# Level 1's attention with score products of 32 rows, its feed-forward normalised by ACT, and earlier steps of the S4D kernel

## The edit

It has five parts.

1. *S4D's first steps in level 0's attention.* ACT makes exp(log_dt) after tile 0, DVE the inverse after tile 2 and the angle after tile 14, POOL the 14 steps of the decay after tile 2 (behind its L679) and one halving (two operations) in each of tiles 4 to 9, ACT the two sines at its end. Their small tiles are held over both stages.
2. *Level 0's feed-forward begins in another order on DVE*, shown below. PE waits for each quantized weight where it is first used. The temporary of the quantization is a part of `g[1]`.
3. *Level 1's attention.* The keys are no longer masked: PE multiplies 32 rows (one head) at a time into four PSUM banks. The probabilities are turned as 64x64 pieces into both halves of the partitions, ACT copies them into the two diagonal blocks of AT, and one product of 128 rows weighs the values. The values are one product for both batches. The film context of tile t−2 is made inside tile t, behind round 1; film and modulation lag three tiles.
4. *Level 1's own feed-forward.* ACT normalises. b2 and the output bias are spread over the partitions by PE (three products of one row, copied by ACT); POOL adds b2 to the text and the output bias to x. PE has no bias products per tile. DVE subtracts the mean and multiplies the gain behind each store, tile by tile.
5. *Output norm.* DVE multiplies with the reciprocal deviation and adds x, tile by tile, then takes 16 statistics and 16 aggregates. PE and POOL have nothing in it.

The diff cut to its core, in this order: level 0's attention (DVE, then POOL behind `with_bias`); level 0's feed-forward (DVE); level 1's attention (PE's scores, turned probabilities and c, then DVE's film context); its feed-forward (PE's bias product, POOL's two additions, DVE's centring behind the store); the output norm (DVE).

```diff
+                    if t == 2:
+                        s4d.inverse_on_vector(dve)
+                    if t == NT - 2:
+                        s4d.angle_on_vector(dve)
...
+                    if t == 2:
+                        s4d.decay_on_gpsimd(pool)
+                    if 4 <= t < 4 + s4d.HALVINGS:
+                        s4d.halving_on_gpsimd(pool, 1)
...
+                on_dve_rstd(dve)
+                norm.on_vector(dve)
                 dve.wait_ge(wsum_done, 1)
...
+                quantized_weights(0, "w1T", wq1[:])
                 quantized(0)
+                quantized_weights(1, "w2T", wq2[:].rearrange("p k n -> p (k n)"))
+                dve.wait_ge(pads_ready, 1)
                 hidden(0)
...
-                    pe.wait_ge(kspread_ready, 2 * t + 2)
                     for b in range(2):
-                        last = pe.matmul(p_scores[b * S:(b + 1) * S, :, :], qT[:, b * S:(b + 1) * S], kspread[:, b, :, :],
-                                         start=True, stop=True)
+                        of = slice(b * S, (b + 1) * S)
+                        for h in range(H):
+                            rows = slice(h * DH, (h + 1) * DH)
+                            last = pe.matmul(p_scores[of, h, :], qT[rows, of], kT[rows, of], start=True, stop=True)
...
                     for h in range(H):
-                        last = pe.matmul(p_at[:], probs[:, h, :], core.ident[:], start=(h == 0), stop=(h == H - 1))
+                        for b in range(2):
+                            of = slice(b * S, (b + 1) * S)
+                            last = pe.matmul(p_at[of, :], probs[of, h, :], core.ident[of, of], start=(h == 0), stop=(h == H - 1),
+                                             skip_group_check=True)
...
-                    for b in range(2):
-                        last = pe.matmul(p_c[:, b * S:(b + 1) * S], v[:, b, :], AT[:, b * S:(b + 1) * S], start=True, stop=True)
-                    last.then_inc(c_done, 1)
+                    pe.matmul(p_c[:], v[:], AT[:], start=True, stop=True).then_inc(c_done, 1)
...
+                        if r == 1 and has(t, -2):
+                            film_context(t - 2)
                     last.then_inc(taken_ready, 1)
-                    if has(t, -1):
-                        film_context(t - 1)
...
-                        last = pe.matmul(p_y[:, i, :], core.ones_row[:], core.row("l1_b2"), start=False, stop=True)
...
+                    pool.tensor_tensor(text.data[:, at, :], text.data[:, at, :], wide(inner[:].unsqueeze(1), [P, TC, D]), ALU.add)
+                    pool.tensor_tensor(core.x[:, at, :], core.x[:, at, :], wide(bias[:].unsqueeze(1), [P, TC, D]), ALU.add)
...
+                    for t in range(c * TC, (c + 1) * TC):
+                        dve.scalar_tensor_tensor(text.data[:, t, :], text.data[:, t, :], text.mv[:, t, 0:1], gain[:],
+                                                 ALU.subtract, ALU.mult).then_inc(centered, 1)
...
+                for t in range(NT):
+                    dve.scalar_tensor_tensor(core.x[:, t, :], text.data[:, t, :], text.rstd[:, t:t + 1], core.x[:, t, :],
+                                             ALU.mult, ALU.add).then_inc(stored, 1)
```

More of the change, by code:

```diff
@@ L762, in on_gpsimd, with halving_on_gpsimd, ts, tt @@
         tt(v["em1"], v["em1"], v["t1"], ALU.mult)
-        for _ in range(self.HALVINGS):
+        self.pool_done = st.n
+    def halving_on_gpsimd(self, pool, times):
+        v = self.v
+        st = Steps(pool, self.pool_steps, self.pool_done)
+        def ts(out, a, s1, s2, op0, op1=ALU.bypass):
+            st.done(pool.tensor_scalar(out, a, s1, s2, op0, op1))
+        def tt(out, x, y, op):
+            st.done(pool.tensor_tensor(out, x, y, op))
+        for _ in range(times):
             ts(v["t1"], v["em1"], 2.0, None, ALU.add)
             tt(v["em1"], v["em1"], v["t1"], ALU.mult)
+        self.pool_done += st.n
+    def on_gpsimd(self, pool):
+        v, w, NS = self.v, self.w, self.NS
+        qre, qim, pa, pb, kernel = self.qre, self.qim, self.pa, self.pb, self.core.kernel
+        st = Steps(pool, self.pool_steps, self.pool_done)
+        def ts(out, a, s1, s2, op0, op1=ALU.bypass):
+            st.done(pool.tensor_scalar(out, a, s1, s2, op0, op1))
+        def tt(out, x, y, op):
+            st.done(pool.tensor_tensor(out, x, y, op))
         pool.wait_ge(self.sines_ready, 2)
@@ L1212, in _ @@
                 tiles(pe, body)
+                film.on_tensor(pe, p_film, NT - 3)
                 values(NT - 1)
@@ L1296, in queries, with weighing @@
                     act.copy(qT[:], p_front[:, 2, :]).then_inc(qT_ready, 1)
-                def values(t):
-                    act.wait_ge(v_done, t + 1)
-                    act.copy(v[:], p_v[:]).then_inc(v_ready, 1)
-                def mean_probs(t):
+                def weighing(t):
                     act.wait_ge(A_turned, t + 1)
-                    act.copy(AT[:], p_at[:]).then_inc(AT_ready, 1)
+                    if t == 0:
+                        act.wait_ge(AT_blank, 1)
+                    for b in range(2):
+                        of = slice(b * S, (b + 1) * S)
+                        last = act.copy(AT[of, of], p_at[of, :])
+                    last.then_inc(AT_ready, 1)
+                    act.copy(v[:], p_v).then_inc(v_ready, 1)
                 def body(t):
@@ L1599, in _ @@
                 pool.wait_ge(moe.drawn, 4)
+                pool.wait_ge(rows_ready, 3)
+                for c in range(NC):
+                    at = slice(c * TC, (c + 1) * TC)
+                    pool.wait_ge(norm.xn_ready, c + 1)
+                    pool.tensor_tensor(text.data[:, at, :], text.data[:, at, :], wide(inner[:].unsqueeze(1), [P, TC, D]), ALU.add)\
+                        .then_inc(inner_added, 1)
+                    pool.tensor_tensor(core.x[:, at, :], core.x[:, at, :], wide(bias[:].unsqueeze(1), [P, TC, D]), ALU.add)\
+                        .then_inc(offset_added, 1)
+                pool.wait_ge(inner_added, NC)
+                pool.wait_ge(offset_added, NC)
             @block.tensor
```

255 lines of the change are left out of this document (117 added, 138 removed).

## The program it belongs to

```
x = x + L0_xattn(x)   x = x + L0_ffn(x)   # 16 heads; ternary weights, int8 activations, a conv of 3 taps, silu
x = x + L1_xattn(x)   x = x + L1_ffn(x)   # below; 8 experts, 2 for each token
x = x + L2_xattn(x)   x = x + L2_ffn(x)
x = x + L3_xattn(x)   x = x + L3_ffn(x)
```

```
Q = (x_text @ Wq) in 4 heads of 32;  K = (x_vision @ Wk) in 4 heads of 32
scores = Q K^T / sqrt(32), -inf where masked
attn   = softmax over the 32 largest of each row, 0 elsewhere;  attn_mean = mean over the heads
c_t    = (attn_mean @ (x_vision @ Wv)) * text_mask
x = layernorm(x_text, g_norm_in, b_norm_in), scaled and shifted by c_t @ W_film_in + b_film_in
y = s4d(x): causal convolution with a kernel K[d, l] made of exp(dt * A) powers, + x * D_skip
y scaled and shifted by c_t @ W_film_out + b_film_out;  xt = x_text + y
h = gelu(layernorm(xt, g_ffn, b_ffn) @ W1 + b1) @ W2 + b2;  xt = xt + h
return layernorm(xt, g_norm_out, b_norm_out)
```

## Baseline

| | us |
|---|---|
| median of 3 runs (1196.5 to 1196.58) | 1196.51 |
| profiled execution, its own time | 1195.89 |
| its span (first to last instruction) | 1194.2 |
| level 0's attention | 12.4 to 111.6 |
| level 0's feed-forward | 112.5 to 221.2 |
| level 1's attention | 222.1 to 395.3 |
| level 1's convolution | 396.25 to 443.8 |
| level 1's own feed-forward | 444.8 to 500.2 |
| level 1's output norm | 501.2 to 524.0 |
| all that follows | 525 to 1194.2 |

### One profiled run, no edit

One profiled execution on the slowest core, in us unless ns is written; L12 is line 12 of the kernel. 1 busy time (PEld: TensorE's weight loads), 2 busy tenths in 40 slices (PEclk: granted clock), 3 DMA queues, 4 the chain that ended last, 5 costly groups with the idle time before them and its releaser, 6 DMA issues. The chain is left out here.

```text
span 1194.2 us, 21152 instructions
## 1 busy us (share of the span) xinstructions
PE 785.8 (66%) x7623; PEld 576.9 (48%) x7633; DVE 755.2 (63%) x2348; ACT 405.2 (34%) x755; POOL 397.9 (33%) x517
## 2 busy tenths in 40 slices
PE   4884587467776868634489916545899999932232
PEld 2653343345554765432279804423578778720111
DVE  4997486686777144555558765675536556558985
ACT  3896531322222203212123222133344444422221
POOL 3444899143344210024624400000012122113553
PEclk9998798555555658855589955766979999975555
DMA  8400000011000005001164320000000000000000
GB/s 294 167 2 2 0 1 1 16 54 56 20 1 1 2 1 88 1 0 52 47 200 159 129 77 1 1 1 0 1 2 2 2 3 2 2 1 0 10 9 18
DMA packets 23418, 42.53 MB, mean 36 GB/s; under 512 B 2658, under 2 KB 13507, under 8 KB 22580
## 3 DMA queue, kind: packets, MB, share of 16 engines
q1 hardware_dynamic: 21044, 36.50, 9.4%
q0 software_dynamic: 2272, 4.69, 1.2%
HBM read 22.56 MB, written 8.40 MB: 26 GB/s over the span
## 5 line engine op out<-in xcount | busy, mean ns | idle before, releaser
L3002 POOL TENSOR_TENSOR l3x_probs<-l3x_E,l3x_inv 128x1024 f32<-128x1024 f32 x16 | 30.9, 1934 | 103.2 <-DVE l3x_inv L3041 103.2
L362 ACT ACT_TABLE_LOAD x9 | 11.5, 1283 | 144.2 <-PEq L151 144.2
L3027 DVE TENSOR_REDUCE l3x_top<-l3x_p_s 128x8 f32<-128x512 f32 x32 | 20.6, 686 | 59.5 <-PE l3x_p_s L2873 59.5
L2016 POOL DMA_INDIRECT moe_replies<-l1gb_inbox x39 | 38.6, 990 | 57.4 <-DVE l1gb_inbox L2151 52.9
L2105 ACT ACTIVATE l1gb_hidden<-l1gb_hidden 128x512 f32<-128x512 f32 x39 | 24.6, 630 | 72.1 <-DVE l1gb_hidden L2137 67.6
L2062 PE MATMUL l1gb_p_h<-l1gb_xT,l1gb_w_now 128*128 128x128 f32 x312 | 44.6, 288 | 6.3 <-issue 4.7
L673 POOL TENSOR_TENSOR l0x_kspread<-l0x_kT,l0x_groupmask 128x512 f32<-128x512 f32 x32 | 32.7, 1044 | 47.5 <-ACT l0x_kT L600 47.5
L917 PE MATMUL l0f_p_h<-l0f_hpad,l0f_taps 128*128 128x512 f32 x96 | 47.0, 639 | 0.0
L3364 PE MATMUL l3fb_p_h<-identity_bf,l3fb_hq 128*128 128x128 bf16 x64 | 8.3, 311 | 55.6 <-DVE l3fb_hq L3302 55.6
L2062 PEld LDWEIGHTS l1gb_p_h<-l1gb_xT,l1gb_w_now 128*128 128x128 f32 x312 | 39.5, 198 | 10.4 <-issue 8.9
L1171 PE MATMUL l1a_p_scores<-l1a_kspread,l1a_qT 128*64 128x256 f32 x64 | 17.5, 638 | 38.5 <-POOL l1a_kspread L1344 38.1
(11 more groups left out here) (658 smaller groups left out, 2533.6 us busy)
## 6 DMA issues: line engine op xcount, KB each, us to landing
l1gb_w_now<-params_l1w SPq DMA_DIRECT2D x39, 256.0 KB, 2.3
params_l1w<-in_l1w SPq DMA_DIRECT2D x2, 2048.0 KB, 12.0
l_toeplitz<-s4d_lags SPq DMA_DIRECT2D x64, 64.0 KB
moe_slots<-l1f_blank SPq DMA_DIRECT2D x1, 2535.0 KB, 16.1
l1gb_inbox<-moe_slots SPq DMA_DIRECT2D x9, 260.0 KB, 5.1
params_l3x<-in_l3x SPq DMA_DIRECT2D x1, 2048.0 KB, 22.6
l1g_rows<-moe_replies SPq DMA_DIRECT2D x8, 256.0 KB, 5.1
params_l2x<-in_l2x SPq DMA_DIRECT2D x1, 1028.5 KB, 16.0
```

Of the source, the lines that this page charges most:

```text
L2016: pool.indirect_dma_start(moe.replies[:, :], bass.IndirectOffsetOnAxis(inbox[:, j, D:D + 1].bitcast(I32), 0), outbox[:, j, :], None).then_ ...
L3002: pool.tensor_tensor(Pn[:], E[:], wide(inv[:].rearrange("p a j -> p j a").unsqueeze(3), [P, J, 2, S]), ALU.mult)\
```

## Expected

In level 1's attention no engine was the bound alone: PE waited for POOL's masked keys, DVE for PE's c. Terms −30.1 + 3.0 − 6.8 − 3.6 − 12.3 = −49.8; 1195.9 − 49.8 + 0.6 = 1146.7 us, range 1137 to 1161.

## Measured

The kernel now needs 4.6% less time.

The changed kernel takes 1140.95 us (median of 4 runs, 1139.86 to 1145.71), the kernel before 1196.55 beside it: a ratio of 0.954, with a 95% interval of 0.9512 to 0.9568. Forecast were 1146.7 us and a range of 1137 to 1161. The profiled execution took 1140.98 us, its span 1139.3, 54.9 less than before. The table cuts both spans at the same landmarks on DVE (start or end of the named operation) and puts the forecast's terms beside them (the 0.4 that it allowed for a longer way to the first scores stands in the second row).

What follows compares the result with a forecast made beforehand.

Steps and rivals of the forecast that it cites:

- Level 1's attention, −30.1: Level 1's attention: without masked keys PE's loop falls to 6.7 us, DVE binds at 7.92 per tile; 30.1 us less.
- the entries' price: Level 1's attention: PE's 32 small-product entries per tile taken at 0.05 us each, 1.6 us in all.
- Level 0's attention, +3.0: Level 0's attention: POOL's early S4D operations delay tile 5's masked keys, not won back; 3.0 us more, bounds 2.0 and 3.6.
- DVE's own five operations go in the same wait: Level 0's attention: DVE's five S4D operations fit in its wait caused by tile 5's late masked keys.
- the lower bound of the forecast: Level 0's attention: the S4D start costs at least 2.0 us, as part of the hole's waits are slack.
- The rival that the early S4D steps don't pay: Level 0's attention: the early S4D start only shifts POOL's work, costing at worst 3.6 us; no chance given.
- Start of level 0's feed-forward, −6.8: Level 0's feed-forward: the new DVE order, negated mean waiting for POOL's taps, starts the first peak 6.8 us earlier.
- −9.5: Start of level 0's feed-forward: the gain if DVE gets in before POOL's taps, 9.5 us; chance 0.07.
- Level 1's feed-forward, −3.6: Level 1's feed-forward: 16 bias products dropped −6.7, three row products +1.9, centring +1.2; 3.6 us less.
- Output norm, −12.3: Level 1's output stage: DVE alone takes 8.9 us instead of 21.2 with POOL in turn; 12.3 us less.
- The slow rival: Level 1's attention: small products at 0.24 us an entry make the kernel slower, 1212 us, deciding from 0.21; chance 0.04.
- the clock's: Level 1's feed-forward: PE's clock falls to the lower level without bias products, some 12 us longer, 1159; chance 0.05.

## Looking back

### Why the prediction was right, and where it was not

The whole came out 5.7 below the forecast: 3.6 by level 1's feed-forward, 1.5 by the stages behind, 1.1 by the way to level 1's first scores, with 1.6 the other way by level 0's attention; the rest are small amounts.

*Level 1's attention, −30.1*: right in size (−29.8 and −1.1) and in what binds after (DVE at 7.9 us a tile, PE 0.6 below). The working had the entries' price right (1.64 us against 1.6); PE's own loop is 7.3 where 6.7 was forecast, with waits of 0.9 and 0.6 for ACT in it. Its account of the old loop was too short. It took the wait for the masked keys to be PE's loss alone; the runs show two loops through PE, ACT, POOL and DVE, with the masked keys in both, and with the film's place behind c in one and DVE's film context in the other. The forecast holds because taking the masked keys away cuts both. That alone, with the shorter turning and c in one product, and the film left as it was, gives all of the gain (115.9 where the whole change has 118.1); the film's order alone gives 27 us of it (120.6). Moving only DVE's film context gives nothing in the whole. Whether the lag of three tiles does anything no run shows: the run with all of the film back and the one with the film's order alone both kept a lag of two for the film product. The film context's move inside the rounds, which the forecast took to help, costs 2.2.

*Level 0's attention, +3.0*: too small, since measured +4.6 with a start 1.1 us earlier (the loads landed earlier), so 5.7 longer in itself. Two steps failed. "DVE's own five operations go in the same wait": they stand a tile ahead of it, and that tile took 6.55 instead of 5.28. And the wait itself was priced without the clock: up to its maximum of tile 5 DVE lost 2.0, the lower bound of the forecast, and then 1.45 more (6.74 against 5.29) in a tile whose products ran at the lower level until some time before 54 us. The tail was 1.3 longer; it lies between 11.5 and 13.9 in profiles with the old code, so that part stays open. The rival that the early S4D steps don't pay came true, and above its worst of 3.6: what they cost here (3.4 by the run with all of them back) is what they won behind it (3.3).

*Start of level 0's feed-forward, −6.8*: right by its steps. The negated mean was held until the taps' end, the first peak came 7.0 us nearer. That POOL's taps came first hung on 0.05 us. But the other order would not have brought −9.5: the run that forces it won 0.3, since the next operation is held up instead.

*Level 1's feed-forward, −3.6*: the direction right, the size half. The failed term is "each costs 0.42": it is 0.59, because the products beside lose their overlap; 16 × 0.59 = 9.5 in place of 6.7. The three row products cost 1.6 (1.9 taken), the centring 1.1 (1.2).

*Output norm, −12.3*: right, term by term (4.29, 3.18, 1.15).

The slow rival did not come: 0.051 us an entry (1.64 / 32) against the 0.21 from which it would have decided. Nor did the clock's: it was 1.00 from 425 to 458 us in level 1's feed-forward.

### What to carry to other kernels

A wait that an engine shows names the last link of a chain, not the link that costs. Before pricing a cut, follow the chain round until it closes, look for a second loop of nearly the same length behind it, and count which links the change cuts: here the change took out the link that both loops share and also moved one link of each, and either gives nearly all of the gain. Work spread into the gaps of an engine is free only if each gap holds its piece whole; here a block that overran one gap was followed by a tile at the lower clock. An instruction's price is its distance plus what its neighbours lose.

### What the runs showed of the hardware

- In level 0's attention of the changed kernel PE waited 2.39 us, its granted clock was 0.50 (the lower of the two levels) from 46.98 to 51 us, and 1.00 again from 54 us on. With POOL's block spread the wait was gone and the clock 1.00 from 33 to 100 us.
- A product of one row between products of 128 rows costs 0.59 us at the clock of 0.99, of which only 0.42 is its own distance.
- Float32 products of 32 rows and 64 columns cost 0.033 us an entry at the lower clock (16 in a group), and 0.0155 for each of 80 further ones; before's entries for the turned probabilities cost 0.24.
- POOL's operation with two SBUF operands held up DVE not only for an operation with two (2.74) but for ones with a single tile, with a column (2.67) and with two constants (2.86). The Trainium skill, "SBUF — State Buffer", section "SBUF: two separate sides", names both cases, DVE operations in a two-port mode and those with two inputs; the runs agree in that both kinds of operation waited, but in which mode those with a single tile ran no row here shows.
